# Layer norm started four units ahead, V copies on VectorE, key product first on GpSimd

## The diff under test

The layer norm of a unit starts four steps ahead of its scores instead of two: DVE takes the statistics, mean and variance of unit r + 4 in step r, POOL its `rstd`, and DVE computes `xn` of unit r + 3, now behind both score differences instead of in front of the row maximum. The residual of the tail moves up between the two score differences. In phase A the two V copies of a step move from ACT to DVE, behind `xn`; in phase B they stay on ACT. On POOL the key product comes first in a step and the powers behind it. The first x transfer brings four units instead of two, two steps are put in front of the pipeline, and the steps of phase B that were a loop are written out. PE's transpose of `xn` stays two units ahead.

```diff
@@ -284,23 +292,15 @@
         def attention_steps(eng, step):
 
 
-            for u in range(-2, 2):
+            for u in range(-4, 2):
                 step(u, u)
             step(2, 2)
             step(3, 3)
-            with eng.Fori(0, 5) as i:
+            with eng.Fori(0, 4) as i:
                 step(i * 2 + 4, 4)
                 step(i * 2 + 5, 5)
-            for u in range(14, 22):
+            for u in range(12, ATT_END):
                 step(u, u)
-            with eng.Fori(0, 2) as i:
-                loop_no[0] = i
-                for n in range(4):
-                    step(i * 4 + (n + 22), n + 22)
-            for u in range(30, ATT_END):
-                step(u, u)
-
-        loop_no = [None]
 
 
         def group(u, r, lag):
...
@@ -423,11 +423,11 @@
             xv = io["x"].rearrange("(n b) t d -> b t n d", b=2)
             sp.wait_ge(s_set, 1)
             for b in range(2):
-                sp.dma_start(x0[SPAD * b:SPAD * b + SEQ, 0:2, :], xv[b, :, 0:2, :]).then_inc(s_x, 16)
+                sp.dma_start(x0[SPAD * b:SPAD * b + SEQ, 0:4, :], xv[b, :, 0:4, :]).then_inc(s_x, 16)
             sp.dma_start(early[:], io["c_early"]).then_inc(s_early, 16)
             sp.wait_ge(s_pset, 3)
             for b in range(2):
-                sp.dma_start(x0[SPAD * b:SPAD * b + SEQ, 2:, :], xv[b, :, 2:, :]).then_inc(s_xrest, 16)
+                sp.dma_start(x0[SPAD * b:SPAD * b + SEQ, 4:, :], xv[b, :, 4:, :]).then_inc(s_xrest, 16)
             sp.dma_start(late[:], io["c_late"]).then_inc(s_late, 16)
             sp.dma_start(w_cross[:], io["w_cross"]).then_inc(s_wx, 16)
             sp.dma_start(gate_b[:], io["gate_b"].partition_broadcast(P)).then_inc(s_wx, 16)
...
@@ -535,14 +535,11 @@
                     if r == 0:
                         pe.wait_ge(s_cast, 2)
                     pe.wait_ge(s_kbd, u + 1)
-                    if in_a(r):
-                        pe.wait_ge(s_qk, u * 2 + 2)
-                    else:
-                        pe.wait_ge(s_ropeq, u + (1 - PAIRS))
                     wait(pe, s_sub, u * 2)
                 if 0 <= r - 2 < UNITS:
+                    if r >= UNITS:
+                        pe.wait_ge(s_res, u - 2)
                     pe.wait_ge(s_otc, u - 1)
-                    wait(pe, s_res, u - 2)
                     for half in range(2):
                         last = nc.tensor.transpose(bank(TAIL, half * P, (half + 1) * P), ot[:, half * P:(half + 1) * P], ident)
                     last.then_inc(s_o, 1)
@@ -639,7 +636,7 @@
                             last = nc.tensor.matmul(ps[SPAD * h:SPAD * (h + 1), at:at + half_d], src[:, SPAD * b:SPAD * (b + 1)],
                                                     wv[:, half_d * h:half_d * (h + 1)], start=True, stop=True)
                     last.then_inc(s_v, 1)
-                if r < 0:
+                if -2 <= r < 0:
                     keep_busy(3, ROUTER)
                 if 0 <= r < UNITS:
                     pe.wait_ge(s_exp, u * 2 + 1)
@@ -764,15 +761,11 @@
                     nc.scalar.activation(qkt[:, par, 1, :], bank(QKV, P, 2 * P), ACT.Identity, bias=cols[:, 1:2]).then_inc(s_qk, 1)
                 if 0 <= r < UNITS:
                     exp_half(u, 1)
-                if 0 <= r + 1 < UNITS:
-                    if r + 1 == 0:
-                        act.wait_ge(s_pset, 7)
+                if in_b(r + 1):
                     act.wait_ge(s_v, u + 2)
-                    wait(act, s_pv, u)
+                    act.wait_ge(s_pv, u)
                     for h in range(2):
-                        v = ps[SPAD * h:SPAD * (h + 1), FRONT * BANK + 2 * P:FRONT * BANK + 3 * P]
-                        nc.scalar.copy(vbd[SPAD * h:SPAD * (h + 1), 1 - par, :, :, h, 0:HD].rearrange("p b m d -> p (b m) d"),
-                                       v.rearrange("p (c d) -> p c d", d=HD)).then_inc(s_vbd, 1)
+                        nc.scalar.copy(value_block(1 - par, h), value_bank(h)).then_inc(s_vbd, 1)
                 if 0 <= r < UNITS:
                     keep_probs(u, 0)
                 if q is not None:
...
@@ -831,22 +824,28 @@
                 nc.vector.tensor_tensor(shifted[:, h, :, :], scores(h), top[:, h, :].unsqueeze(2).broadcast_to([P, HH, SEQ]),
                                         ALU.subtract).then_inc(s_sub, 1)
 
+            def source(u, r, ahead):
+                return x0[:, u + ahead, :] if in_a(r + ahead) else x1[:, u + (ahead - PAIRS), :]
+
+            def take_stats(u, r):
+                if r + 4 == 4:
+                    dve.wait_ge(s_xrest, 32)
+                nc.vector.bn_stats(stats[:], source(u, r, 4)).then_inc(s_stats, 1)
+
+            def less_mean(u, r):
+                par = r % 2
+                dve.wait_ge(s_rstd, u + 4)
+                wait(dve, s_xt, u + 2)
+                nc.vector.tensor_scalar(xn[:, 1 - par, :], source(u, r, 3), meanvar[:, 1 - par, 0:1], rstd[:, 1 - par:2 - par],
+                                        ALU.subtract, ALU.mult).then_inc(s_xn, 1)
+
             def step(u, r):
                 par = r % 2
-                front, tail, here = 0 <= r + 2 < UNITS, 0 <= r - 2 < UNITS, 0 <= r < UNITS
+                coming, front, tail, here = 0 <= r + 4 < UNITS, 0 <= r + 3 < UNITS, 0 <= r - 2 < UNITS, 0 <= r < UNITS
 
                 qn, qc, qs = group(u, r, R_XN), group(u, r, R_LOGIT), group(u, r, R_SLOT)
-                if front:
-                    src = x0[:, u + 2, :] if in_a(r + 2) else x1[:, u + (2 - PAIRS), :]
-                    if r + 2 == 2:
-                        dve.wait_ge(s_xrest, 32)
-                    if in_b(r + 2):
-                        dve.wait_ge(s_res, u + (3 - PAIRS))
-                    nc.vector.bn_stats(stats[:], src).then_inc(s_stats, 1)
-                if qn is not None:
-                    dve.wait_ge(s_res, u - 2)
-                    for n in range(2):
-                        nc.vector.bn_stats(stats3[:, n, :], x2[:, qn * 2 + n, :]).then_inc(r_stats, 1)
+                if front and r < 0:
+                    less_mean(u, r)
                 if in_b(r + 1):
                     if r + 1 == PAIRS:
                         dve.wait_ge(s_late, 16)
@@ -855,46 +854,63 @@
                     nc.vector.tensor_tensor(
                         ropes[:].rearrange("p m (b t) -> p m b t", b=2), bank(QKV).rearrange("p (m b t) -> p m b t", m=4, b=2),
                         rope.unsqueeze(2).broadcast_to([P, 4, 2, SPAD]), ALU.mult).then_inc(s_rope, 1)
-                if front:
-                    n1, = known(dve, u + 3)
-                    dve.wait_ge(s_stats, n1)
-                    nc.vector.bn_aggr(meanvar[:, par, :], stats[:]).then_inc(s_aggr, 1)
-                if qn is not None:
-                    n1, = known(dve, qn * 2 + 2)
-                    dve.wait_ge(r_stats, n1)
-                    for n in range(2):
-                        nc.vector.bn_aggr(meanvar3[:, n, :], stats3[:, n, :]).then_inc(r_aggr, 1)
-                if front:
-                    dve.wait_ge(s_aggr, u + 3)
-                    nc.vector.tensor_scalar(vareps[:, par:par + 1], meanvar[:, par, 1:2], LN_EPS, None, ALU.add).then_inc(s_var, 1)
-                if r == -2:
-                    dve.wait_ge(s_early, 16)
-                    nc.vector.tensor_copy(identb[:], ident).then_inc(s_cast, 1)
-                    nc.vector.tensor_copy(mask[:], maskf).then_inc(s_cast, 1)
                 if tail:
                     dve.wait_ge(s_o, u - 1)
                     o = bank(TAIL, 0, HEADS * VW).rearrange("p (h d) -> p h d", d=VW)
                     nc.vector.reciprocal(rden[:], o[:, :, HD]).then_inc(s_rden, 1)
-                if qn is not None:
-                    dve.wait_ge(r_aggr, qn * 2 + 2)
-                    nc.vector.tensor_scalar(vareps3[:], meanvar3[:, :, 1], LN_EPS, None, ALU.add).then_inc(r_var, 1)
+                if coming:
+                    take_stats(u, r)
                 if r == R_TAIL:
                     tile_step(-1, -1)
                 if tail:
                     dve.wait_ge(s_rden, u - 1)
                     wait(dve, s_yt, u - 2)
                     nc.vector.tensor_tensor(yn[:], o[:, :, 0:HD], rden[:].unsqueeze(2).broadcast_to([P, HEADS, HD]), ALU.mult).then_inc(s_yn, 1)
+                if coming:
+                    n1, = known(dve, u + 5)
+                    dve.wait_ge(s_stats, n1)
+                    nc.vector.bn_aggr(meanvar[:, par, :], stats[:]).then_inc(s_aggr, 1)
+                if qn is not None:
+                    dve.wait_ge(s_res, u - 2)
+                    for n in range(2):
+                        nc.vector.bn_stats(stats3[:, n, :], x2[:, qn * 2 + n, :]).then_inc(r_stats, 1)
+                if coming:
+                    dve.wait_ge(s_aggr, u + 5)
+                    nc.vector.tensor_scalar(vareps[:, par:par + 1], meanvar[:, par, 1:2], LN_EPS, None, ALU.add).then_inc(s_var, 1)
+                if qn is not None:
+                    n1, = known(dve, qn * 2 + 2)
```

(68 more changed lines are left out.)

## The computation

```python
# x: (32, 56, 128) f32, 16 heads of 8; layer norm over the last axis, eps 1e-5
def attn(x):                                     # causal self-attention
    q, k, v = split(x @ W_attn + b_attn)         # 16 heads each
    att = softmax(where(causal, q @ k.T / sqrt(8), -inf))
    return (att @ v) @ W_proj + b_proj
def xattn(query, ctx):                           # keys and values from ctx, rotary q and k
    q, k, v = query @ q_w.T + q_b, ctx @ k_w.T + k_b, ctx @ v_w.T + v_b
    scores = rope(q) * 8 ** -0.5 @ rope(k).T     # a key counts where 0 <= q_pos - k_pos <= 64
    return (softmax(scores) @ v) @ o_w.T + o_b
def ffn(x):                                      # 8 experts of width 512, the best 2 of each token
    return sum_over_top2(softmax_weight * (gelu(x @ w1[e] + b1[e]) @ w2[e] + b2[e]))
x = x + attn(layernorm(x))
x = x + xattn(layernorm(x), ctx)
x = x + ffn(layernorm(x))
```

## The kernel as it stood

| quantity | value |
|---|---|
| time, median of 3 runs (lowest to highest) | 322.23 us (321.99 to 324.02) |
| the profiled execution: its time, its span | 324.01 us, 322.3 us |
| busy of the span: PE, DVE, ACT, POOL | 81%, 72%, 57%, 56% |
| 60 to 80 us (phase A), busy: PE, DVE, ACT, POOL | 18.22, 16.77, 14.34, 7.70 us |
| 180 to 200 us (phase B), busy: PE, DVE, ACT, POOL | 14.54, 14.64, 10.46, 15.75 us |
| 250 to 300 us (expert tiles), PE busy | 49.81 us |
| `rstd` power on POOL, x32 | mean 553 ns, 73.1 us idle before it, for DVE's `vareps` |
| `kbd` product on POOL, x32 | mean 1689 ns, 2.5 us idle before it |
| `xn` on DVE, x32 | shortest 340, median 746, longest 2592 ns; 12.2 us idle before it, for `rstd` |
| V copies on ACT (`vbd`), x64 | median 260 ns |
| row maximum on DVE (`top`), first start | 17.96 us |

### Profiler output for the unedited kernel

One profiled execution on the slowest core, in us unless ns is written; L12 is line 12 of the kernel. 1 busy time (PEld: TensorE's weight loads), 2 busy tenths in 40 slices (PEclk: granted clock), 3 DMA queues, 4 the chain that ended last, 5 costly groups with the idle time before them and its releaser, 6 DMA issues. The chain is left out here.

```text
span 322.3 us, 10534 instructions
## 1 busy us (share of the span) xinstructions
PE 261.5 (81%) x3182; PEld 204.6 (63%) x3199; DVE 231.2 (72%) x781; ACT 183.7 (57%) x532; POOL 179.1 (56%) x200
## 2 busy tenths in 40 slices
PE   7677899899999999987869787877898999999300
PEld 6435556565556767674647555555798999999200
DVE  3578788898888888886968696866499457655241
ACT  2236776767676666756555556654555666667100
POOL 5354542524336464756867677665558756445442
PEclk9969999999999999999998998988799999999855
DMA  7993000000000000000100000001323322221083
GB/s 158 307 316 87 3 2 0 0 0 0 0 0 14 20 11 16 9 12 21 31 20 25 22 14 14 18 29 40 74 65 94 97 72 68 62 63 41 16 259 80
DMA packets 19018, 17.58 MB, mean 55 GB/s; under 512 B 2901, under 2 KB 14601, under 8 KB 18984
## 3 DMA queue, kind: packets, MB, share of 16 engines
q1 hardware_dynamic: 15050, 11.54, 13.8%
q0 software_dynamic: 2304, 3.98, 3.8%
q10 hardware_dynamic: 1630, 1.65, 1.7%
HBM read 11.93 MB, written 5.94 MB: 55 GB/s over the span
## 5 line engine op out<-in xcount | busy, mean ns | idle before, releaser
L1163 POOL TENSOR_TENSOR rstd<-vareps,neghalf 128x1 f32<-128x1 f32 x32 | 17.7, 553 | 73.1 <-DVE vareps L869 73.1
L1182 POOL TENSOR_TENSOR kbd<-qkt,early 128x896 f32<-128x896 f32 x32 | 54.0, 1689 | 2.5 <-ACT qkt L764 1.1
L719 ACT ACTIVATE probs<-shifted 128x448 f32<-128x448 f32 x64 | 36.9, 576 | 22.7 <-DVE shifted L831 22.1
L1219 POOL DMA_INDIRECT expert_out<-outrow,dest x35 | 34.7, 991 | 24.0 <-DVE weight L1096 15.2
L1140 POOL DMA_INDIRECT expert_slots<-rows,slot x32 | 32.3, 1011 | 25.9 <-DVE slot L960 19.1
L523 PE MATMUL ps<-early,probs 128*128 128x128 f32 x256 | 41.4, 285 | 3.0 <-ACT probs L719 2.2
L892 DVE TENSOR_SCALAR xn<-x,meanvar,rstd 128x128 f32 (+1 forms) x32 | 33.2, 1037 | 12.2 <-POOL rstd L1163 12.2
L724 ACT COPY pt<-ps 128x512 f32<-128x512 f32 x64 | 37.5, 586 | 6.8 <-PE ps L523 4.7
L802 ACT ACTIVATE hidt<-ps,w_now 128x128 f32<-128x128 f32 x140 | 40.2, 376 | 0.1
L831 DVE TENSOR_TENSOR shifted<-ps,top 128x448 f32<-128x448 f32 x64 | 38.0, 619 | 3.1 <-DVE top L826 0.5
L681 PE MATMUL ps<-xgt,w_now 128*128 128x128 f32 x280 | 38.8, 283 | 1.2 <-DVE w_now L1075 1.1
(11 more groups left out here) (178 smaller groups left out, 532.7 us busy)
## 6 DMA issues: line engine op xcount, KB each, us to landing
w<-in_w SPq DMA_DIRECT2D x1, 2048.0 KB, 9.6
later_rows<-expert_slots SPq DMA_DIRECT2D x25, 65.0 KB
context<-in_ctx SPq DMA_DIRECT2D x32, 28.0 KB
y<-expert_out ACTq DMA_DIRECT2D x4, 224.0 KB
y<-expert_out SPq DMA_DIRECT2D x4, 224.0 KB
x<-in_x SPq DMA_DIRECT2D x2, 392.0 KB
early_rows<-expert_slots SPq DMA_DIRECT2D x10, 65.0 KB, 1.9
expert_out<-outrow,dest POOLq DMA_INDIRECT x35, 2.3
```

What stands on the lines that cost most here:

```text
L719: nc.scalar.activation(probs[:, h, :, 0:SEQ], shifted[:, h, :, :], ACT.Exp).then_inc(s_exp, 1)
L1182: nc.gpsimd.tensor_tensor(kbd[:, 1 - par, :, :, :], keys.unsqueeze(2).broadcast_to([P, 2, HH, SEQ]), headsel.unsqueeze(1).unsqueeze(3).bro ...
L1219: nc.gpsimd.indirect_dma_start(ybuf, bass.IndirectOffsetOnAxis(ap=dest[:, n:n + 1], axis=0), outrow[:, n, :], None, bounds_check=2 * YROWS ...
```

## Forecast, written ahead of the run

The prediction took a loop through GpSimd's power and key product to hold phase A, with PE allowing little below 5 us a step. It summed 322.2 - 7 (phase A) - 5 (phase B) - 2 (start) = 308 us, range 301 to 316.

## Measured

Run time went down by 3.4%.

The changed kernel takes 312.3 us (median of 4 runs, 310.75 to 315.46) against 322.25 us before (median of 4 runs, 321.99 to 324.02): the ratio is 0.966, with a 95% interval of 0.960 to 0.973. The forecast was 308 us.

What follows compares the result with a forecast made beforehand.

Steps and rivals of the forecast that it cites:

- The loop of phase A: Phase A: ACT's key activation, GpSimd's power and product, then held `xn` delay the next row maximum, giving 5.62 us per step.
- the forecast's length for a step with a hold: Phase A after the change: the maximum follows the key product's end, about 5.2 us after the one before.
- `vareps` held by the product: Phase A: `vareps` is held to the key product's end as `gapsum` was, limiting the gain to 7 us over 16 steps.
- The start: Before the first maximum: it comes some 2 us sooner, since no `xn` held by a product stands before it.
- Phase B: 5 us forecast: Phase B: waits for `rstd` and `xn`, about 12 us together, go, but product holds return some; 5 us kept.
- phase B's `vareps` would be held: Phase B: the product holds `vareps` and the maximum behind it in many steps, so only 5 us is kept.
- The V copies: Phase A: they add 0.5 us to DVE, within time in which it would wait for the product anyway.

## Looking back

### Why the prediction was right in direction and 4 us too low

**The main cause.** Before the change VectorE computed a unit's `xn` in the step that also computed its variance. So it had to wait for GpSimd's power, and GpSimd went straight on to its key product of 1.69 us, which then held `xn` (1.70 us in every second step and 1.1 to 1.2 in the others, where its shortest was 0.34) and the row maximum behind it. Starting the layer norm two units earlier breaks this, since `xn` then takes a power that was ready a step before. With that lookahead alone, the V copies and GpSimd's order as before, the kernel took 311.85 us against 322.36 (ratio 0.964, 0.959 to 0.969), the same within the intervals as the whole change at 0.966, and a step of phase A fell from 5.62 to 4.92 us. Even with `xn` also put back in front of the maximum it took 309.78 us (ratio 0.959, 0.955 to 0.964): an `xn` whose power is a step old runs before the product starts. All runs kept the statistics and the residual in their new places on VectorE, so what these two moves bring alone was not tested. They do not remove the hold: with them in place, but `xn` in front of the maximum and the product first, `xn` was held again.

**The loop of phase A: the hold and the length rightly read, one link wrong.** The forecast was that a loop from ScalarE's key activation through GpSimd's power and product to the held `xn` and the maximum set the 5.62 us. Timeline of the kernel before:

```profile
78.60 0.15 DVE L869 TENSOR_SCALAR vareps<-meanvar 128x1 f32<-128x1 f32 x1
...
78.91 0.55 POOL L1163 TENSOR_TENSOR rstd<-vareps,neghalf 128x1 f32<-128x1 f32 x1 [3.42 <-DVE vareps L869]
```

What started the power was `vareps`, VectorE's own work behind the score differences, and the product (79.43) started behind the power. The key activation ended at 78.83, while GpSimd still had the power in front of it, and set nothing. It was so close behind `vareps` (78.75) that taking the power out could win only about its own 0.55 us, so the forecast's length for a step with a hold came out nearly right by luck: 5.2 us (with 3.37 us in it where the rows give 78.83 - 75.50 = 3.33), and 5.10 us measured. That was with `xn` put back in front of the maximum and the product first: now the product did wait for the key activation, 3.40 us behind the maximum, and `xn` took 0.81 us and ended with it. The Trainium skill, SBUF — State Buffer, section "SBUF: two separate sides", calls the port pair that VectorE and GpSimd share an exclusive lock that blocks the later one for the whole instruction; by that rule `xn` should end with the product, and the trace agrees (0.81 us, ending at 66.36 where the product ends at 66.28).

**The step that was wrong: `vareps` held by the product.** The forecast took from `gapsum`, an operation of the router two elements wide that took 1.01 us beside a product, that `vareps` (the variance plus epsilon) would be held as well, so that the step would be 5.2 us, 7 us gained in 16 steps. `vareps` is one element wide, and took 0.15 us inside the product; the step fell to 4.92 us, where TensorE is busy 29.6 us of 30. Phase A gained 7.6 us in the profiled execution, in which one early step took 7.18 us at the lower clock and the last one 5.81 us. In the profile with the V copies back on ScalarE, where that early step took 4.81 us, phase A took 80.85 us instead of 83.12, a gain of 9.9 us. Made two elements wide, the same `vareps` was held to the product's end and the step was 5.03 us; the kernel took 314.49 us (ratio 0.973, 0.967 to 0.978), which is not clear of the change's own interval. The Trainium skill, Advanced Engine Details and Errata, section "VectorE Performance Modes", gives the two-port mode to operations on SBUF whose outermost non-unit dimensions are even, or odd, above one and equal, and says that this mode and GpSimd block each other; by that rule two wide is held and one wide is not, and the trace agrees (580 ns against 154 ns, medians).

**The start: a gain of 2 us forecast, a loss of 1.5 measured.** The reason given was that no `xn` held by a product stands before the first maximum. The one right in front of it did go: from the end of the last `vareps` to that maximum it was 2.28 us before and 0.04 us after. But another stands further ahead, that of the third unit, held 1.70 us by the first product, and the first cast of the biases was held 1.77 us (0.44 before) by the second. VectorE's work on the biases began 2.4 us later than before and took 1.3 us longer, and the first maximum started at 19.46 us instead of 17.96. The later beginning has a second source: the first statistics, which wait for x, began at 5.55 us instead of 4.76, and at 5.68 to 6.31 us in the profiles of the experiments. The first transfer of x now brings four units; that this is the reason was not tested. With the powers in front of the product the first maximum started at 18.59, with the V copies on ScalarE at 19.26, and with both at 17.47 us. Counted from the first statistics these are 12.55, 13.14 and 11.79 us, against 13.91 with the whole change and 13.20 before; so the two parts of the change that bring nothing later cost 2 us here, in one profile each. In the profiled execution TensorE, which had waited, was then granted 0.50 of its clock from 20 to 30 us (0.77 before), and one step took 7.18 us, where the profile with the V copies on ScalarE, granted 0.77 there, has 4.81. The profile with the wide `vareps`, granted 0.50 there as well, has 6.78 for that step.

**Phase B: 5 us forecast.** It gained 2.1 us in the profiled execution, and 5.5 us in the profile with the V copies of phase A on ScalarE, whose phase B is the same code. The two differ most in one step, 9.19 us against 6.89, and in the last, 7.54 against 6.13 us. The first of these lies in a stretch where TensorE was granted 0.50 (145 to 150 us), the other where it was granted 0.83 (195 to 205 us); the second execution was granted 1.00 in both, and fell to 0.66 only from 140 to 145 us, where its step took 7.05 us against 6.56. So the difference of 3.5 us goes with the clock. The waits of VectorE for `rstd` fell from 12.2 to 1.8 us. The steps without the router gained nothing: they were 5.49 us before and are 5.49 us now, with TensorE busy 18.67 us of 19 (100 to 119 us). The forecast that phase B's `vareps` would be held, and the maximum behind it, is true only of the router's own, two elements wide, which took up to 1.29 us. No run shows that this hold decided anything over the phase: in the three runs with the powers in front of the product it took 0.20 us at most, and phase B took 97.9 to 99.5 us, against 95.8 and 99.3 with the hold. How the gain divides between the waits and the rest was not tested.

**Sum.** Forecast were 7 + 5 + 2 = 14 us; the medians show 9.9 and the two profiled spans 8.5. In the profiled execution phase A came in as forecast, but by luck, through two errors that nearly offset (a step shorter than forecast, and slow steps at its ends), the start was off by 3.5 us, and phase B by some 3. The V copies, said to cost nothing in the steps of phase A, cost nothing there: the step is 4.92 us either way.

### What to carry to other kernels

When a short VectorE operation lasts as long as a GpSimd instruction beside it, look at what put the two side by side: here a result that GpSimd had to deliver within the same step. Making that result one step older removed the collision with the held operation left in its place, and the two other parts of the change, GpSimd's order and the moved copies, brought nothing measurable. Before pricing such a hold on another operation, find a row of the same width, for one and two elements did not behave alike; and work out the first steps by themselves, since there the order that suits the steady state can collide.

### What was not expected of the hardware

- `vareps` one element wide ran in 136 to 155 ns in all 32 steps, 21 times beside a key product; two elements wide it took up to 1429 ns. Statistics (0.25 us) and aggregates (0.17 us) ran unheld inside the product as well.
- In the kernel after the maximum, which reads PSUM, was not lengthened by the product (1.08 to 1.09 us), though in phase B it overlapped it by 1.03 us; nor were the V copies, also from PSUM (0.61 us for two, overlapping it by some 0.2 us).
- Between executions of the kernel after, the times spread from 310.75 to 315.46 us, with a mean granted clock of 0.945 and 0.925 at the two ends. Differences of 1 to 3 us between the variants whose steps are 4.92 to 4.99 us (309.8 to 312.9 us) are therefore not ranked here.
